# TensorE's outer loop over pairs of head groups, written out as a row of inner loops

## The chip, the cores and the metric

The kernel runs on one core of one Trainium2 chip. Its metric is the device time of one execution in microseconds (us), lower is better. The comparison is between medians of several runs. Beside them stands one execution that the hardware profiler recorded; all rows below are from it.

## What is computed

The input x is [2, 2048, 512] in float32. Four layers follow each other: a low-rank gated update of x, a rotation of pairs of features, a transformer block (16 heads of 32, 2048 tokens, an additive attention bias of [2, 16, 2048, 2048] float32 and a padding mask, then a gated feed-forward of 512 to 2048 to 512), and an expert feed-forward whose weights are picked by an index per sequence. The part that the change touches, cut to what matters:

```python
q = (x @ Wq + bq).reshape(B, S, N_HEAD, HEAD_DIM).transpose(0, 2, 1, 3)
scores = jnp.einsum('bhqd,bhkd->bhqk', q / math.sqrt(HEAD_DIM), k)
scores = scores + attention_bias
scores = jnp.where(src_mask, -jnp.inf, scores.astype(jnp.float32))
probs = jax.nn.softmax(scores, axis=-1).astype(v.dtype)
ctx = jnp.einsum('bhqk,bhkd->bhqd', probs, v)
```

The bias alone is 512 MiB, which the attention reads once.

## The kernel before

The kernel is written engine by engine: each of the five engines (TensorE, VectorE, ScalarE, GpSimd, SyncE) has its own instruction stream with its own loops, and they meet only through semaphores. Between the stages stands a barrier of all engines. The stages are `constants`, `embed`, `project`, `attend`, `mix` and `feeds`.

**The attention** (`attend`). A head group is four heads of one sequence, so there are 8 groups (B * NHG). A group has 16 blocks of 128 queries (NB), and a block has four units, one per head: 128 queries by 2048 keys. Per unit SyncE loads 1 MiB of bias into one of eight buffers `unit`, GpSimd adds the mask to 1920 of its columns (L903), TensorE makes the scores (L924), VectorE adds scores and bias and takes the maximum (L1060), ScalarE takes the exponent (L1001), TensorE turns the result in 128 by 128 squares (L939), ScalarE and VectorE copy them out of PSUM (L1008, L1082), and TensorE multiplies by V (L958). SyncE loads the bias for a buffer once TensorE has turned what was in it, so each load is let go by TensorE two blocks ahead of its use. The loads of K for the next group go out in three blocks of a group (`K_AT`) and at its end.

**TensorE's loops.** Two blocks, that is eight slots of one unit, are one iteration of the inner loop `pairs` (L977); the order within a slot is fixed by hand: scores of unit j, turning of unit j - 2, multiplication by V for unit j - 6. A group is one inner loop of eight iterations. Which of the two sets of K buffers a group reads (`kst[par]`) is fixed when the program is written, so the code of even and odd groups differs. Groups 0 and 1 have inner loops of their own (group 0 starts with two blocks written out). Groups 2 to 7 are run by an outer loop of three iterations (L984), each holding two inner loops, one for an even and one for an odd group. SyncE, VectorE, ScalarE and GpSimd have their own loops, which the change leaves alone.

**The feed-forward layers** (`feeds`) come last. TensorE runs the 8 token groups of the gated layer and then the 8 of the expert layer, each with 192 products into `ff_fp` (L1557) and 192 into `ff_acc` (L1569). In both layers a loop of three iterations of two groups each (L1409 for the gated layer, L1414 for the expert layer) is followed by the last two groups written out. The expert layer also turns its input on TensorE (L1544).

Of the kernel before, what the change touches and what calls it, by code (L numbers as in the profile page):

```python
# [37 lines left out]
B, S, D = 2, 2048, 512  # L38
# [16 lines left out]
NHG = H // HG  # L55
# [711 lines left out]
def attend(k, i, keep, scr):  # L767
# [18 lines left out]
    with ExitStack() as ctx:  # L786
# [59 lines left out]
        with nc.Block() as block:  # L846
# [63 lines left out]
            @block.tensor  # L910
            def _(pe):
                mm = nc.tensor.matmul

                def scores(s, g, par, t, h):
                    n = s * HG + h
                    if h == 0:
                        pe.wait_ge(q_loaded[t], (s // 2) * 64 + 64)
                    pe.wait_ge(k_loaded[h], g * 64 + 64)
                    for half in range(2):
                        pe.wait_ge(added[half], n + 1)  # L920
                        for c in range(2):
                            cols = slice(half * HALF + c * 512, half * HALF + (c + 1) * 512)
                            at = score_ps[half][:, c * 512:(c + 1) * 512]
                            last = mm(at, qst[t][:, h, :], kst[par][h][:, cols], start=True, stop=True)  # L924
                        last.then_inc(score_ready, 1)

                def bank_for(s, idx):
                    n = idx % T_BANKS
                    pe.wait_ge(turn_free[n], s * FILLS[n] + idx // T_BANKS + 1)
                    return turn_ps[n]  # L930

                def turn(s, t, h):
                    pe.wait_ge(exp_done, s * HG + h + 1)
                    src = unit[t * HG + h]
                    for j in range(GRP):
                        at = bank_for(s, h * GRP + j)
                        for kk in range(GRP):
                            keys = slice((j * GRP + kk) * P, (j * GRP + kk + 1) * P)
                            last = nc.tensor.transpose(at[:, kk * P:(kk + 1) * P], src[:, keys], keep.eye[:])  # L939
                        last.then_inc(turned, 1)  # L940

                def turn_inverse(s, t):
                    pe.wait_ge(inv_ready, s + 1)
                    at = bank_for(s, HG * GRP)
                    for h in range(HG):
                        last = mm(at[h * DH:(h + 1) * DH, 0:P], inv_total[:, t, h:h + 1].to_broadcast([P, DH]), keep.eye[:], start=True, stop=True)
                    last.then_inc(inv_turned, 1)

                def weigh(s, t, c):
                    if c == 0:  # L950
                        for n in range(T_BANKS):
                            mine = [idx for idx in range(HG * GRP) if idx % T_BANKS == n]
                            pe.wait_ge(turn_free[n], s * FILLS[n] + len(mine) + 1)
                        pe.wait_ge(normed, s + 1)
                    pe.wait_ge(v_loaded[c], (s // NB) * 16 + 16)
                    for kt in range(c * GRP, (c + 1) * GRP):
                        for h in range(HG):
                            last = mm(out_ps[h * DH:(h + 1) * DH, 0:P], vt[:, kt, h * DH:(h + 1) * DH], probs_t[t][:, h, kt, :],  # L958
                                      start=(kt == 0), stop=(kt == KT - 1))
                    last.then_inc(pv_quarter, 1)  # L960

                def slot(s0, g, par, j, begin, end):

                    if not end:
                        scores(s0 + j // HG, g, par, (j // HG) % 2, j % HG)
                    m = j - LAG
                    if not (begin and m < 0) and not (end and m >= 0):
                        turn(s0 + m // HG, (m // HG) % 2, m % HG)
                    m = j - PV_LAG
                    if not (begin and m < 0) and not (end and m >= 0):  # L970
                        weigh(s0 + m // HG, (m // HG) % 2, m % HG)
                    m = j - LAG - HG + 1
                    if m % HG == 0 and not (begin and m < 0) and not (end and m >= 0):
                        turn_inverse(s0 + m // HG, (m // HG) % 2)

                def pairs(g, par, first):
                    with pe.Fori(first, NB // 2) as it:  # L977
                        for j in range(NU):
                            slot(it * 2 + g * NB, g, par, j, False, False)
                for j in range(NU):  # L980
                    slot(0, 0, 0, j, True, False)
                pairs(0, 0, 1)
                pairs(1, 1, 0)
                with pe.Fori(1, B * NHG // 2) as gp:  # L984
                    for par in range(2):
                        pairs(gp * 2 + par, par, 0)
                for j in range(PV_LAG):
                    slot(BLOCKS, B * NHG, 0, j, False, True)

# [835 lines left out]
```

## Time and profile before

| what | value |
|---|---|
| median of 3 runs | 4524.55 us (4510.57 to 4528.7) |
| the profiled execution, its own time | 4522.06 us |
| its span, first to last instruction | 4520.4 us |
| TensorE busy | 4185.6 us, 93% |
| VectorE / GpSimd / ScalarE busy | 65% / 56% / 48% |
| attention, roughly | 720 to 2815 us of the span |
| feed-forward layers, roughly | 3020 to 4520 us of the span |

Times in the rows are us from the span's start unless marked ns. PE is TensorE's matmul, PEld its weight load, PEldq its sequencer (waits, registers, branches), DVE VectorE, ACT ScalarE, POOL GpSimd. PEclk is the clock that TensorE was granted, as a share of the higher of its two levels: 1.00 is 2.4 GHz, 0.50 is 1.2 GHz. "Busy" is the time covered by instructions; "issue" names a wait for nothing that the profile shows.

### The profile page before, as it was taken

The page shows a single profiled execution, that of the slowest core. Times are in us where ns is not written, and L with a number is a line of the kernel's source. Part 1 is how long each engine was busy: PE and PEld are TensorE (multiplying, and loading weights), DVE is VectorE, ACT ScalarE, POOL GpSimd, SP SyncE. Part 2 cuts the span into 40 slices and gives each one's busy share as a digit, 9 for nine tenths or more (in the row PEclk, how much of TensorE's full clock was granted, in tenths as well). Part 3 has the DMA queues.
Part 4 walks back from the last instruction along what each step waited for, and adds up shares of the span by engine and source line. Part 5 has one row for each costly group of instructions (what it writes and reads, how often), then busy time and mean ns, then how long its engine had stood idle before and what let it go on. Part 6 is the DMA issues. An engine that isn't in the chain of part 4 may idle for free. (4 is left out here: it accounts for less than half of the span.)

```text
span 4520.4 us, 102857 instructions
## 1 busy us (share of the span) xinstructions
PE 4185.6 (93%) x36474; PEld 3338.4 (74%) x36474; DVE 2916.5 (65%) x5906; ACT 2186.7 (48%) x3131; POOL 2526.2 (56%) x1000
## 2 busy tenths in 40 slices
PE   4687996999999999999999999769999999999997
PEld 1344885888888887888878887557777788787886
DVE  5554334999999998999989997644444343334333
ACT  4322113888888887888878887321111111111111
POOL 2033004999999999999999997640000034126312
PEclk9687997999999999999999999889999999999999
DMA  7444558999999999999999996750001012012100
GB/s 244 139 167 177 218 209 275 335 332 333 336 341 335 340 334 322 335 327 349 326 317 334 341 322 222 250 166 29 28 28 56 28 61 75 29 45 83 63 28 28
DMA packets 336620, 938.70 MB, mean 208 GB/s; under 512 B 43410, under 2 KB 141714, under 8 KB 266836
## 3 DMA queue, kind: packets, MB, share of 16 engines
q1 hardware_dynamic: 326884, 904.50, 58.6%
q0 software_dynamic: 9584, 32.25, 2.4%
q8 instruction: 86, 1.41, 0.1%
q14 instruction: 66, 0.54, 0.0%
HBM read 808.70 MB, written 127.93 MB: 207 GB/s over the span
## 5 line engine op out<-in xcount | busy, mean ns | idle before, releaser
L903 POOL TENSOR_TENSOR unit<-unit,mask 128x1920 f32<-128x1920 f32 x512 | 1962.0, 3883 | 414.9 <-DMA unit<-in_bias 332.2
L1060 DVE CUSTOM_DVE_ANT_0 unit<-score_ps,unit 128x1024 f32<-128x1024 f32 x1024 | 1247.8, 1219 | 157.1 <-PE score_ps L924 101.1
L1001 ACT ACTIVATE unit<-unit,neg_max 128x2048 f32<-128x2048 f32 x512 | 1027.8, 2007 | 19.8 <-DVE neg_max L1075 19.8
L939 PE MATMUL turn_ps<-eye,unit 128*128 128x128 f32 x8192 | 999.9, 276 | 0.9 <-ACT unit L1001 0.6
L939 PEld LDWEIGHTS turn_ps<-eye,unit 128*128 128x128 f32 x8192 | 913.3, 142 | 106.5 <-DVE probs_t L1082 31.3
L1008 ACT COPY probs_t<-turn_ps 128x512 f32<-128x512 f32 x1280 | 719.9, 584 | 367.0 <-PE turn_ps L939 367.0
L1557 PE MATMUL ff_fp<-ff_ht,w 128*128 128x512 f32 x3072 | 770.3, 400 | 37.2 <-DVE ff_ht L1664 17.1
L1569 PE MATMUL ff_acc<-w,ff_hid 128*128 128x512 f32 x3072 | 758.9, 396 | 0.0
L1557 PEld LDWEIGHTS ff_fp<-ff_ht,w 128*128 128x128 f32 x3072 | 578.0, 189 | 183.0 <-issue 24.8
L1569 PEld LDWEIGHTS ff_acc<-w,ff_hid 128*128 128x128 f32 x3072 | 577.5, 188 | 140.3
L924 PE MATMUL score_ps<-k_stack,q_stack 128*128 128x512 f32 x2048 | 621.2, 424 | 54.4 <-DVE part_max L1060 24.2
L958 PE MATMUL out_ps<-probs_t,v_tile 128*32 128x128 f32 x16384 | 553.3, 276 | 0.5 <-ACT inv_t L1014 0.5
L1082 DVE COPY probs_t<-turn_ps 128x512 f32<-128x512 f32 x768 | 525.5, 684 | 3.8 <-PE turn_ps L939 3.7
L924 PEld LDWEIGHTS score_ps<-k_stack,q_stack 128*128 128x128 f32 x2048 | 345.7, 189 | 212.3 <-issue 134.6
L1673 DVE CAST ff_hid<-ff_sig 128x512 fp32r<-128x512 f32 x256 | 161.5, 631 | 500.2 <-PE ff_acc L1569 499.6
L958 PEld LDWEIGHTS out_ps<-probs_t,v_tile 128*32 128x32 f32 x16384 | 416.7, 109 | 86.2 <-issue 86.1
L1488 POOL TENSOR_TENSOR ff_res<-ff_res,ff_gate_out 128x2048 f32<-128x2048 f32 x8 | 37.2, 4649 | 635.7 <-DMA ff_res<-x_dram 614.1
L1610 ACT ACTIVATE ff_sig<-ff_fp,ff_gate_b 128x512 f32<-128x512 f32 x128 | 88.2, 690 | 588.7 <-PE ff_fp L1557 586.1
L1607 ACT ACTIVATE ff_sig<-ff_fp,ff_expert_in 128x512 f32<-128x512 f32 x128 | 88.3, 690 | 442.0 <-PE ff_fp L1557 437.0
L1495 POOL TENSOR_TENSOR ff_res<-ff_res,ff_gamma 128x512 f32<-128x512 f32 x32 | 42.3, 1321 | 357.8 <-DVE ff_res L1699 357.8
L1670 DVE SCALAR_TENSOR_TENSOR ff_sig<-ff_fp,ff_gate_in,ff_sig 128x512 f32<-128x512 f32 x128 | 95.9, 749 | 221.9 <-ACT ff_sig L1610 221.9
L1675 DVE TENSOR_TENSOR ff_hid<-ff_sig,ff_hid 128x512 fp32r<-128x512 f32 x256 | 216.4, 845 | 8.8
(201 smaller groups left out, 3273.9 us busy)
## 6 DMA issues: line engine op xcount, KB each, us to landing
unit<-in_bias SPq DMA_DIRECT2D x512, 1024.0 KB, 8.9
mask<-mask_dram SPq DMA_DIRECT2D x128, 512.0 KB, 7.1
q_stack<-q_dram SPq DMA_DIRECT2D x512, 64.0 KB, 4.7
k_stack<-k_dram SPq DMA_DIRECT2D x128, 256.0 KB, 8.0
mask_dram<-mask_bf SPq DMA_DIRECT2D x32, 512.0 KB, 3.6
x2t<-x2t_dram SPq DMA_DIRECT2D x16, 1024.0 KB, 7.8
q_dram<-qk_parts SPq DMA_DIRECT2D x32, 512.0 KB, 2.8
k_dram<-qk_parts SPq DMA_DIRECT2D x32, 512.0 KB, 2.7
```

The lines of the kernel that those rows point to most:

```text
L903: nc.gpsimd.tensor_tensor(unit[u][:, 0:POOLED], unit[u][:, 0:POOLED], mask[r % 2][:, 0:POOLED], ALU.add).then_inc(unit_masked, 1)
L924: last = mm(at, qst[t][:, h, :], kst[par][h][:, cols], start=True, stop=True)
L939: last = nc.tensor.transpose(at[:, kk * P:(kk + 1) * P], src[:, keys], keep.eye[:])
L958: last = mm(out_ps[h * DH:(h + 1) * DH, 0:P], vt[:, kt, h * DH:(h + 1) * DH], probs_t[t][:, h, kt, :], start=(kt == 0), stop=(kt == KT - 1))
L1001: nc.scalar.activation(unit[u][:], unit[u][:], ACT.Exp, bias=neg_max[:, u:u + 1], accum_out=total[:, t, h:h + 1]).then_inc(exp_done, 1)
L1008: nc.scalar.copy(probs_t[t][:, h, j * GRP:(j + 1) * GRP, :].rearrange("p k q -> p (k q)"), turn_ps[idx % T_BANKS][:]).then_inc(turn_free[i ...
L1060: nc.vector.tensor_tensor_reduce(out=unit[u][:, cols], in0=score_ps[half][:], in1=unit[u][:, cols], scale=1.0, scalar=LOWEST, op0=ALU.add, ...
L1082: nc.vector.tensor_copy(probs_t[t][:, h, j * GRP:(j + 1) * GRP, :].rearrange("p k q -> p (k q)"), turn_ps[idx % T_BANKS][:]).then_inc(turn ...
L1557: last = mm(fp[fc % 2][:], keep.w1[w][:, c, fc * P:(fc + 1) * P], ht[n][a][:, c, :], start=(m == 1), stop=(m == 3 * C))
L1569: last = mm(acc[t][:], hid[fc % 2][a][:, tok], keep.w2[w][:, fc, :], start=(fc == 0 and m == 0), stop=(fc == FC - 1 and m == 2))
L1673: nc.vector.tensor_copy(hid[fc % 2][0][:], sig[fc % 2][:]).then_inc(hid_high, 1)
L1675: nc.vector.tensor_tensor(hid[fc % 2][1][:], sig[fc % 2][:], hid[fc % 2][0][:].bitcast(F32), ALU.subtract).then_inc(hid_low, 1)
```

## The change

The outer Python-side construct `Fori(1, 4)` on TensorE goes. In its place the program text holds one inner loop for each of the groups 2 to 7, with the group's number as a constant. With those of groups 0 and 1 that makes eight inner loops in a row. Nothing else of the source differs.

```diff
@@ -981,9 +981,8 @@
                     slot(0, 0, 0, j, True, False)
                 pairs(0, 0, 1)
                 pairs(1, 1, 0)
-                with pe.Fori(1, B * NHG // 2) as gp:
-                    for par in range(2):
-                        pairs(gp * 2 + par, par, 0)
+                for g in range(2, B * NHG):
+                    pairs(g, g % 2, 0)
                 for j in range(PV_LAG):
                     slot(BLOCKS, B * NHG, 0, j, False, True)
```

On TensorE, where group 1's inner loop ends and group 2 begins, the difference of the two programs reads as follows (ISA and REGISTER_ALU are the sequencer's instructions for waits and counters; `score_ps<-k_stack_0,q_stack` is the score product of a unit with the even set of K buffers).

```order
 L977 REGISTER_ALU
 L977 COMPARE_AND_BRANCH
-L984 UNCONDITIONAL_BRANCH
 L977 UNCONDITIONAL_BRANCH
 L977 ISA
-L917 REGISTER_ALU
-L918 ISA
 L920 ISA
 L924 MATMUL score_ps<-k_stack_0,q_stack 128x512 x4
```

The entry of the outer loop is gone, and two instructions per iteration that made waits out of its counter.

On TensorE, where group 3's inner loop ends, the program before compares and jumps back to group 2's code, and the changed one goes on to group 4's own.

```order
 L977 REGISTER_ALU
 L977 COMPARE_AND_BRANCH
-L984 REGISTER_ALU
-L984 COMPARE_AND_BRANCH
+L977 UNCONDITIONAL_BRANCH
+L977 ISA
+L920 ISA
+L924 MATMUL score_ps<-k_stack_0,q_stack 128x512 x4
+L933 ISA
+L929 ISA
+L939 MATMUL turn_ps<-eye,unit 128x128 x4
```

The jump back to L984 is gone; four more inner loops stand in the program instead. UNCONDITIONAL_BRANCH here is the mark of a loop's head.

On TensorE, at the head of the expert layer's loop, the program before has these rows (`ff_fp<-ff_ht,w_0` is the first product of the feed-forward).

```order
L1414 UNCONDITIONAL_BRANCH
L1414 ISA
L1557 MATMUL ff_fp<-ff_ht,w_0 128x512 x2
L1557 MATMUL ff_fp<-ff_ht,w_1 128x512
L1557 MATMUL ff_fp<-ff_ht,w_0 128x512 x2
```

And the changed one, whose lines count one less:

```order
L1413 UNCONDITIONAL_BRANCH
L1413 ISA
L1556 MATMUL ff_fp<-ff_ht,w_0 128x512 x2
L1556 MATMUL ff_fp<-ff_ht,w_1 128x512
L1556 MATMUL ff_fp<-ff_ht,w_0 128x512 x2
```

The rows are the same, and so are all others of the feed-forward; only their place in TensorE's program moves back. The built TensorE program grows from 832,064 to 1,066,688 bytes, at 64 bytes an instruction from 13,001 to 16,667. Of these 120 and 126 are marks that name the target of a jump, so 12,881 and 16,541 are instructions to run: 3,660 more.

## Rows read from the trace of the kernel before

**Rows 1.** The page's busy times: engine, us, share of the span, instructions.

```profile
PE 4185.6 (93%) x36474; PEld 3338.4 (74%) x36474; DVE 2916.5 (65%) x5906; ACT 2186.7 (48%) x3131; POOL 2526.2 (56%) x1000
```

**Rows 2.** Busy time by stage, all engines: attention, then feed-forward; columns in its head.

```profile
core 0: us, PE busy (x) PEld busy (x) DVE busy (x) ACT busy (x) POOL busy (x), PEclk, DMA share, GB/s
720.00:2815.00 2095.00, 2051.61 (x27609) 1702.50 (x27613) 1885.22 (x4095) 1711.37 (x2432) 1962.03 (x512) 0.99 0.97 328
3030.00:4520.00 1490.00, 1449.97 (x6241) 1162.09 (x6239) 593.57 (x867) 227.84 (x338) 322.39 (x274) 0.99 0.13 44
```

**Rows 3.** TensorE in the outer loop's three iterations: stretch, us, PE busy, PEclk, DMA.

```profile
1255.70:1766.70 511.00, 509.15 (x6928) 1.00 0.99 337
1766.70:2287.10 520.40, 512.44 (x6922) 0.99 0.97 331
2287.10:2804.70 517.60, 510.73 (x6924) 0.99 0.91 315
```

**Rows 4.** Branches by line: duration ns min/median/max, first and last start.

```profile
L984 PEldq COMPARE_BRANCH  x3: 76/4518/4839, 1766.7 to 2804.7; - x3
...
L977 PEldq COMPARE_BRANCH  x63: 76/215/238, 805.6 to 2804.4; - x63
...
L1409 PEldq COMPARE_BRANCH  x3: 76/208/215, 3208.6 to 3569.9; - x3
...
L1414 PEldq COMPARE_BRANCH  x3: 83/3597/3761, 3935.9 to 4321.2; - x3
```

**Rows 5.** Timeline of TensorE around 1766: start, us, work, count, idle before.

```profile
1766.11 1.08 PE L958 MATMUL out_ps<-probs_t,v_tile 128*32 128x128 f32 x32
1772.00 2.07 PE L924 MATMUL score_ps<-k_stack,q_stack 128*128 128x512 f32 x4 [4.82 <-issue]
```

**Rows 6.** TensorE after that stall, short stretches; columns as in Rows 3.

```profile
1774.00:1776.00 2.00, 2.00 (x12) 0.50 0.98 262
1776.00:1780.00 4.00, 4.00 (x46) 0.76 0.78 235
1780.00:1785.00 5.00, 5.00 (x70) 1.00 0.74 283
```

**Rows 7.** TensorE's waits in 800 to 1255: who, for whom, us, times, longest.

```profile
PE score_ps L924 <- DVE part_max L1060: 3.9, 4, 1.0
```

**Rows 8.** The same view for 1767 to 2287, the outer loop's second iteration.

```profile
PE score_ps L924 <- issue: 5.0, 2, 4.8
PE score_ps L924 <- DVE part_max L1060: 1.6, 2, 1.2
```

**Rows 9.** DMA queues of the page: the queue's packets, MB, share of 16 engines.

```profile
q8 instruction: 86, 1.41, 0.1%
```

**Rows 10.** That queue in 1515 to 1548, where group 2's loop ends and group 3's begins.

```profile
q8 instruction: 4, 0.07, 0.8%
```

**Rows 11.** The same in 3752 to 3935 (expert loop, first iteration) and 3930 to 4125.

```profile
q8 instruction: 7, 0.11, 0.3%
...
q8 instruction: 9, 0.15, 0.3%
```

**Rows 12.** Timeline of TensorE at the jump at 3935.9, and at the one at 3208.6.

```profile
3939.88 0.79 PE L1557 MATMUL ff_fp<-ff_ht,w 128*128 128x512 f32 x1 [4.24 <-issue]
3942.91 4.63 PE L1557 MATMUL ff_fp<-ff_ht,w 128*128 128x512 f32 x10 [2.24 <-issue]
...
3209.00 3.06 PE L1557 MATMUL ff_fp<-ff_ht,w 128*128 128x512 f32 x12 [0.68 <-PE ff_acc L1569]
```

**Rows 13.** TensorE in single token groups of the expert layer; columns as in Rows 3.

```profile
3844.00:3935.90 91.90, 91.61 (x400) 1.00 0.10 35
3935.90:4037.20 101.30, 94.81 (x400) 0.95 0.10 32
4037.20:4129.10 91.90, 91.61 (x400) 1.00 0.25 78
4129.10:4229.30 100.20, 93.95 (x400) 0.97 0.28 85
```

## The prediction, made before the changed kernel ran

> **What bounds the kernel now.** I read the busy times first [rows 1], then the stages [rows 2], then the stretches around the loop that the change takes out. TensorE leads with 93% of the span. In the attention it is busy for 2051.6 of 2095.0 us, beside a DMA share of 0.97 and 1962 us on GpSimd, so it is the bound, but the bias stream and the masking follow it closely. In the feed-forward it is busy for 1450.0 of 1490.0 us and everything else is far behind. So an idle stretch of TensorE costs its own length in both stages, if the others don't become late in the attention.
>
> The outer loop's three iterations do the same work, 32 blocks each, but take 511.0, 520.4 and 517.6 us [rows 3]. The first is nearly solid (509.15 us busy). The other two begin with a jump back to L984. The loop's three branch instructions took 4839, 4518 and 76 ns: the third is not taken [rows 4]. After the first jump TensorE stood idle for 4.82 us and waited for nothing that the profile shows [rows 5]. Then it ran at 0.50 of its clock, the lower level, and at 0.76 in the next 4 us [rows 6]. The inner loops' 63 branches took 238 ns at most, the gated layer's (L1409) 215 ns. The expert layer's (L1414) took 3761 and 3597 ns when taken [rows 4].
>
> **Which jumps are slow.** A queue of kind "instruction" brought 86 packets and 1.41 MB, so 16 KB a packet [rows 9], which at 64 bytes is 256 instructions. Counted in the trace between branches, an iteration of L1409 is 1596 instructions of TensorE and its sequencer, one of L1414 1675 (2 x 400 products [rows 13], as many weight loads, 75 of the sequencer), one of an inner loop 914 to 918; an iteration of L984 is 1839 instructions of code. The inner loops and L1409 are fast, L1414 and L984 are slow. In the first iteration of L1414, 7 packets came, but 9 around the jump and the second one [rows 11]: after a slow jump the code is brought again. Length alone would put the limit between 1596 and 1675. Packets give a sharper reading. After the slow jump at 3935.9 TensorE did one product, stood idle for 2.24 us more, and went on [rows 12]. The stream there is a register instruction, a weight load, the product: so the packet ends about 3 instructions into L1414's loop. From this one anchor all others follow. L1414's 1675 instructions are 3, then six packets (1536), then 136: 8 packets touched, slow. L1409 begins 3187 instructions earlier, 118 before a packet's end; 118 + 5 x 256 = 1398 leaves 198: 7 packets, fast. L984 touches 8, slow. An inner loop touches 4 or 5. All fit "7 packets stay, 8 don't".
>
> The Trainium skill (Runtime: NRT & Kernel Launch, Instruction fetch mechanics) gives TensorE a store of 128 KiB or 2048 instructions, filled in 16 KiB blocks, and says that a taken branch whose target isn't held must wait for a fetch. Taken by length alone it would let all three loops stay and make this change worth 0; the 4518 ns branch of rows 4 contradicts that. Taken as eight blocks of which one is already the next, it is the count of packets above.
>
> **Term 1, the attention: the two slow jumps go.** Against the clean first iteration the other two are longer by 520.4 - 511.0 = 9.4 and 517.6 - 511.0 = 6.6 us [rows 3], together 16.0 us: idle time, slow clock, and what followed. What replaces the jumps is falling through into new code. That happens already at the changes from group 0 to 1, 1 to 2 and 2 to 3; at the last one, 4 packets came within 33 us [rows 10] beside a DMA share of 0.99, and the stretch has only 1.85 us idle in all [rows 3]. I cost it at nothing; its cover is the fetch of the next packet while one of about 9 us is run. The removed register instructions ran beside the matmuls: nothing.
>
> Not all of the 16.0 us will stay. Each stall let GpSimd and the bias loads run ahead of TensorE, and that lead covers later hiccups of the DMA (a group's K loads delay the bias). With little lead TensorE waited for VectorE, which waited for GpSimd: 3.9 us in 4 waits in the groups 0 and 1 [rows 7], 1.6 us late in the second iteration in spite of the stall before it [rows 8], nothing in the first. So a group costs between 0 and some 2 us of this. For the four groups 4 to 7 I give back 3.5 us, near the mean of these (5.5 us in six groups are 3.7 in four). Term 1: -12.5 us; bounds -16 (nothing given back) and -8.
>
> The Trainium skill (Advanced Engine Details and Errata, Control Flow Timing) prices a compare-and-branch at some 108 ns. By that the three removed ones would be worth 0.3 us; the trace has 9.4 us for two of them and decides.
>
> **Term 2, the expert loop moves to where it is fast.** The changed program has 3,660 more instructions ahead of the feed-forward. That is 14 packets of 256 and 76 more. So L1414's loop no longer begins 3 instructions before a packet's end but 73 behind a packet's start: 183 are left in that packet, 1675 - 183 = 1492 = 5 x 256 + 212, which makes 7 packets. By the count it turns fast. A group of tokens takes 91.9 us there; the two that begin with a slow jump took 101.3 and 100.2 [rows 13]. Gain: 9.4 + 8.3 = 17.7 us, of which 6.5 and 6.2 us are idle time and the rest the slow clock.
>
> **Term 3, the gated loop moves to where it is slow.** It begins 118 - 76 = 42 instructions before a packet's end; 1596 - 42 = 1554 = 6 x 256 + 18. It touches an eighth packet by 18 instructions, so its two taken branches turn slow. The trace of before doesn't have this stall. Bounds: from below the idle time alone, 4.2 us less the 0.68 us that the loop's head waits anyway [rows 12], 3.5; from above the dearer expert jump, 9.4. With 42 instructions in the first packet the second stall of 2.24 us should mostly be hidden behind some 20 products, so I take one idle stretch, 3.5 us, and the slow clock of the expert jumps (9.4 - 5.8 = 3.6 and 8.3 - 5.5 = 2.8, mean 3.2): 6.7 us each. Term 3: +13.4 us (bounds +7 and +18.8).
>
> **Sum.** -12.5 - 17.7 + 13.4 = -16.8 us, or -0.37%. From the profiled execution's 4522.06 (its span and 1.66 us around it): 4505.3. From the median of the runs, 2.5 us higher: 4507.8. I say 4506.
>
> **Rivals.** (a) Length decides, not packets: the limit is between 1596 and 1675, the feed-forward stays as it is. Only term 1: 4510 (profiled) to 4512. For it: it explains rows 4 just as well. Against it: the second idle stretch after a single product. (b) The gated loop stays fast and the expert loop turns fast as well, since 18 instructions are a thin margin for an anchor that is good to a few: -12.5 - 17.7 = -30.2, 4492 to 4494. (c) The attention gives all back: with DMA at 0.97 to 0.99 [rows 2, 3] TensorE arrives earlier at data that isn't there, term 1 is 0: -4.3, 4518 to 4520. Against it: the first iteration ran at TensorE's own pace with a DMA share of 0.99. (d) Slower: an inner loop of the four new ones doesn't stay after all, at its own place in the program. Then each of its 7 taken branches costs what the outer one did, 6.6 to 9.4 us, so 46 to 66 us for one loop: 4552 to 4574. It decides from 8 packets on; 918 instructions touch 5 at most, and four inner loops at four places had no branch over 238 ns [rows 4]. (e) The change doesn't do what it says: TensorE's order stays as it is, and the rows of the difference show the jump gone; nothing left of this rival.
>
> **How the numbers follow.** Forecast 0.50; (a) 0.20; (b) 0.12; (c) 0.12; (d) 0.03; 0.03 for what I don't see, on either side. The likeliest is 4506. The range reaches from (b), 4490, to (c) with a spread of a few us above it, 4521. About 0.5%, 22.6 us, is what a measurement of this kernel can tell from no change. Faster by more: all of (b) and the low tail of the forecast, where term 3 is at its lower bound (-12.5 - 17.7 + 7 = -23.2) or little is given back: 0.12 + 0.10 = 0.22. Slower by more: (d) and half of the unseen, 0.04. The same: 0.74.
>
> **What would show it.** Right: no branch over 300 ns and no idle stretch of 4 us on TensorE in the attention; group pairs 2-3, 4-5, 6-7 of 511 to 514 us each; the expert loop's branch near 210 ns and its groups all near 92 us; the gated loop's two taken branches at 3 to 5 us, with the groups behind them at 95 to 100 us in place of 90.3 (four groups in 3569.9 - 3208.6 = 361.3 us [rows 4]). Wrong in term 1: waits of scores for VectorE of more than 4 us in the groups 4 to 7. Wrong in the packet count: L1409's and L1414's branches as before (a), or L1409's fast and L1414's fast (b). What would upset it all is an inner branch of several us.

## The result, and the profile after

The changed kernel takes 4498.23 us in the median of 8 runs (4489.64 to 4508.8), the kernel before 4522.31 us in 8 runs beside it (4508.61 to 4530.72). The ratio is 0.9951, with a 95% interval of 0.9933 to 0.997: 0.49% faster by the ratio, between 14 and 30 us by its interval, and 24 us by the medians. The forecast was 4506 in a range of 4490 to 4521. The profiled execution of the changed kernel took 4506.16 us, its span is 4504.5 us against 4520.4.

The branch lines of the changed kernel, in the same view as [rows 4] (L1408 and L1413 are the gated and the expert loop, L1409 and L1414 before):

```profile
L977 PEldq FUSED_REGOPS  x63: 103/106/135, 775.4 to 2756.3; - x63
L977 PEldq ALU_OP  x63: 32/32/32, 809.2 to 2787.7; - x63
L977 PEldq COMPARE_BRANCH  x63: 76/208/232, 809.3 to 2787.8; - x63
...
L1408 PEldq COMPARE_BRANCH  x3: 76/3410/3515, 3198.7 to 3570.8; - x3
...
L1413 PEldq COMPARE_BRANCH  x3: 83/226/227, 3936.8 to 4305.3; - x3
```

No branch of the attention takes longer than 232 ns. The gated loop's two taken branches, 208 and 215 ns before, take 3.4 and 3.5 us, and the expert loop's, 3.6 and 3.8 us before, take 0.23 us: the feed-forward has swapped its slow jumps, though no line of it was edited.

TensorE in single token groups of the changed kernel, gated and then expert (columns: stretch, us, PE busy (x), PEclk, DMA share, GB/s):

```profile
3108.50:3198.70 90.20, 89.86 (x384) 1.00 0.10 36
3198.70:3293.80 95.10, 91.40 (x384) 0.98 0.09 34
...
3384.20:3480.50 96.30, 92.42 (x384) 0.96 0.09 34
...
3844.90:3936.80 91.90, 91.62 (x400) 1.00 0.10 35
3936.80:4029.00 92.20, 91.62 (x400) 1.00 0.10 34
...
4121.10:4213.30 92.20, 91.62 (x400) 1.00 0.28 91
```

The two gated groups behind a slow jump are 4.9 and 6.1 us longer than the one ahead, together 11.0. The expert groups that had 101.30 and 100.20 us [rows 13] now have 92.20 each, together 17.1 us less.

The timeline of the changed kernel at the first of the gated jumps:

```profile
3202.26 4.60 PE L1556 MATMUL ff_fp<-ff_ht,w 128*128 128x512 f32 x12 [3.87 <-issue]
3206.70 2.96 PE L1568 MATMUL ff_acc<-w,ff_hid 128*128 128x512 f32 x12
```

TensorE behind this idle stretch, columns as above:

```profile
3203.00:3206.00 3.00, 3.00 (x8) 0.53 0.06 20
3206.00:3210.00 4.00, 4.00 (x19) 1.00 0.90 321
```

One idle stretch of 3.87 us and then twelve products in a row, the first of them near the lower clock level: the second stretch, which followed a single product in [rows 12], isn't there. With 42 instructions left in the first packet the next one arrives in time.

The attention, in the stretches that answer to [rows 3]:

```profile
1253.60:1762.90 509.30, 508.27 (x6920) 1.00 0.99 338
1762.90:2276.90 514.00, 509.69 (x6924) 1.00 1.01 335
2276.90:2787.80 510.90, 508.62 (x6920) 1.00 0.94 319
```

1534.2 us in place of 1549.0, so 14.8 us less in groups 2 to 7. The first pair of groups had no slow jump before and is nevertheless 1.7 us shorter. In single groups of the changed kernel it shows where:

```profile
1253.60:1507.50 253.90, 253.90 (x3468) 1.00 0.98 339
1507.50:1762.90 255.40, 254.38 (x3464) 1.00 0.99 337
```

The first of the two, in which TensorE never waits, takes 253.9 us. In the kernel before no group inside the outer loop was under 255.2. What TensorE waited for in the attention of the changed kernel (1 wait of 1.0 us in groups 2 and 3; the row is for groups 4 and 5):

```profile
PE score_ps L924 <- DVE part_max L1059: 3.6, 4, 1.2
```

So three things are to be told apart: the swap in the feed-forward, the two jumps of the attention, and whatever made every group that doesn't wait 1.3 to 1.5 us shorter.

A fourth stands in no term of the forecast. From the first product of the mix stage to the first of the feed-forward the kernel before takes 181.8 us (from 2834.6 to 3016.4) and the changed one 188.0 (from 2818.1 to 3006.2). What TensorE waited for there, before and after:

```profile
PE mix_op L1289 <- DVE ctx_t L1341: 0.2, 1, 0.2
PE mix_op L1288 <- DVE ctx_t L1340: 6.4, 6, 3.0
```

So the two profiled executions differ by only 15.9 us: 14.8 less in groups 2 to 7, some 6 less in groups 0 and 1 (whose code is unedited, and which vary from 526 to 535 us over all thirteen traces), 5.7 less in the feed-forward, 6.2 more in the mix stage and 4 more ahead of the attention. Why the mix stage is longer isn't shown. It takes 188.3 and 187.1 us in the traces of e11 and e4, 182.5 and 183.7 in those of e2 and e3, and 179.2 to 181.8 in the other eight. The profiled executions of the changed kernel, e2, e3, e4 and e11 all lie 8 to 11 us above their kernels' medians, so it may belong to the execution and not to the kernel.

### The profile page after: what moved, and what is told of

It is laid out like the page before. It is cut to its first block and busy times, and to the rows that moved or that the text cites. A ratio compares the mean times of both kernels' runs of the same rounds, so it can differ in the third digit from the quotient of the medians.

```text
span 4504.5 us, 102751 instructions
## 1 busy us (share of the span) xinstructions
PE 4185.1 (93%) x36474; PEld 3331.2 (74%) x36474; DVE 2922.7 (65%) x5906; ACT 2184.1 (48%) x3131; POOL 2525.7 (56%) x1000
```

## The experiments

All but e4 move code by idle semaphore increments, `sem_inc` on a semaphore that nobody waits for, on TensorE at the start of the mix stage; e9 has them in the attention, e10 in both. "Begins n before a packet's end" counts as in the prediction, from the expert loop's anchor.

### e1: the kernel before with 30 idle increments

```diff
+                for _ in range(30):
+                    pe.sem_inc(pad, 1)
                 pe.wait_ge(consts_loaded, 16 * len(loads))
                 product(0)
```

> The kernel before with 30 idle semaphore increments on TensorE at the start of the mix stage, where TensorE waits 18 us for a load anyway. Only the place of the feed-forward code changes. Packets decide: the gated loop begins 88 and the expert loop 229 instructions before a packet's end, both touch 7 packets; gated branches stay near 210 ns, the expert loop's two taken ones fall from 3.6-3.8 us to near 0.2 us and two expert token groups from 100-101 to 92 us: 17 us faster (4505 where before is 4522). Length decides: nothing changes, 4522, expert branches stay at 3.6 us or more. The outer attention loop's two jumps stay at 4.5 us or more in either case.

Measured: 4505.29 us against 4519.38, ratio 0.9967 (0.9954 to 0.998). Its branch lines (the gated loop's line, then the expert's, is three higher than before):

```profile
L984 PEldq COMPARE_BRANCH  x3: 76/5319/6298, 1764.5 to 2804.0; - x3
...
L1412 PEldq COMPARE_BRANCH  x3: 76/207/215, 3206.5 to 3567.9; - x3
...
L1417 PEldq COMPARE_BRANCH  x3: 76/207/211, 3933.9 to 4302.3; - x3
```

Thirty instructions that do nothing make the kernel 14 us faster by the medians (17 were expected). Both feed-forward loops are fast at once, with lengths unchanged, so length as the rule is out. The outer loop's jumps stay slow.

### e7 and e8: both sides of the edge

The same edit with 54 and with 66 increments.

> The kernel before with 54 increments at the start of the mix stage: the gated loop begins 64 instructions before a packet's end, 4 more than the 60 from which 1596 instructions fit in 7 packets. Packets, with the anchor right to 3 instructions: gated branches fast (0.21 us), expert (205) fast. If the anchor is off by 5 or more in the one direction, the gated loop is slow here.

> The kernel before with 66 increments: the gated loop begins 52 instructions before a packet's end, 8 fewer than 60: 8 packets. Packets: its two taken branches are slow, 3.4 to 3.6 us, expert ones fast. With e7, which differs by 12 idle instructions only, this brackets the boundary. If length decides, e7 and e8 are alike.

Measured, in one run each: 4497.91 and 4515.76 us. A single total says little here, the branches are what counts. The gated loop's branches in e7:

```profile
L1412 PEldq COMPARE_BRANCH  x3: 76/208/215, 3201.4 to 3562.7; - x3
```

and in e8:

```profile
L1412 PEldq COMPARE_BRANCH  x3: 79/3537/3805, 3208.5 to 3580.5; - x3
```

The expert loop's are fast in both (215 and 227 ns at most). Twelve idle instructions decide between 0.2 and 3.5 us. The edge lies between 64 and 52 instructions before a packet's end; the count put it at 60.

### e11: the swap alone

The same edit with 76 increments, the shift that the change itself brings (14 whole packets and 76).

> The kernel before with 76 increments at the start of the mix stage, so that only the feed-forward moves, to where the change puts it: gated loop 42 instructions before a packet's end (8 packets, slow), expert loop 183 (7, fast). Gated branches 3.4 to 3.8 us, expert ones 0.2 us, outer loop's jumps slow as before. The feed-forward is 6 us shorter (17 gained, 11 lost): about 4516, ratio 0.998 to 0.9995.

Measured: 4514.73 us against 4523.05, ratio 0.9988 (0.9976 to 1.0).

```profile
L984 PEldq COMPARE_BRANCH  x3: 76/4979/5584, 1771.6 to 2807.5; - x3
...
L1412 PEldq COMPARE_BRANCH  x3: 79/3767/3800, 3217.4 to 3590.1; - x3
...
L1417 PEldq COMPARE_BRANCH  x3: 76/218/227, 3956.1 to 4324.5; - x3
```

The pattern of the changed kernel's feed-forward, made in the kernel before. From the first product of the feed-forward to the end its trace has 1497.8 us, the kernel before 1504.0. The total, 8 us by the medians and 5 by the ratio, fits these 6 us, though its interval just reaches no change.

### e2: the attention's part alone, first try

The changed kernel with 180 increments at the same place.

> The changed kernel with 180 idle increments on TensorE at the start of the mix stage, so that the feed-forward code stands in its packets as in the kernel before (118 and 3 instructions before a packet's end). This is the attention's part of the change alone. Packets: gated branches near 0.21 us, expert branches 3.6 to 3.8 us, feed-forward as before; the attention's groups 4 to 7 take 1025 us or less in place of 1038; total 10 to 16 us faster than before. If the attention gives all back: 0 to 3 us faster. If the feed-forward's swap had to do with the attention's loop and not with the place: gated slow and expert fast as in the changed kernel.

Measured: 4517.57 us against 4519.38, ratio 0.9994 (0.9983 to 1.0004). 10 to 16 us had been expected; by the total, the attention would have gained nothing. The branches are as expected (gated 216 ns at most, expert 3.8 and 3.9 us). But the timeline at the start of the mix stage in e2 says:

```profile
2838.24 1.19 PE L1289 MATMUL mix_op<-wo,ctx_t 128*128 128x512 f32 x2 [31.09 <-issue]
```

and in the changed kernel:

```profile
2818.14 1.22 PE L1288 MATMUL mix_op<-wo,ctx_t 128*128 128x512 f32 x2 [18.46 <-DMA beta<-in_beta]
```

180 increments don't fit into a wait of 18 us; they made TensorE start 12.6 us late. The experiment carried a cost of its own, as large as what it was to measure.

### e3: both loops fast, first try

The changed kernel with 210 increments.

> The changed kernel with 210 idle increments on TensorE at the start of the mix stage: gated loop 88, expert loop 229 instructions before a packet's end, both 7 packets. Packets: no branch over 300 ns in the feed-forward, gated groups all near 90.3 us and expert ones near 92 us; 11 us faster than the changed kernel and 28 to 35 us faster than before (about 4490). Length, or anything that goes with the program's total size: as the changed kernel, one of the two loops stays slow.

Measured: 4508.93 us against 4519.38, ratio 0.9971 (0.9959 to 0.9982), not the 4490 expected. All feed-forward branches are under 220 ns, as the count of packets wants, and the mix stage starts after 35.69 us idle, 17.2 us more than in the changed kernel. The 30 increments more than in e2 added 4.6 us, so about 0.15 us each.

### e6: the attention's part alone, without that cost

One iteration of the mix stage's loop is written out, which moves what is behind it by that much useful code, and 50 increments are enough for the rest:

```diff
+                for _ in range(50):
+                    pe.sem_inc(pad, 1)
                 pe.wait_ge(consts_loaded, 16 * len(loads))
                 product(0)
-                with pe.Fori(1, NG) as g:
+                turn_h(0)
+                product(1)
+                with pe.Fori(2, NG) as g:
```

> The attention's part of the change alone, this time without e2's cost at the mix stage's start: attention loops written out, one mix iteration written out and 50 increments, gated loop 118 and expert loop 3 instructions before a packet's end as in the kernel before. Expert branches 3.6 us or more, gated ones 0.21 us. The attention is 12 to 17 us shorter and so is the whole: 4503 to 4508, ratio 0.996 to 0.9975. If the attention gave the gain back: ratio 0.999 or more.

Measured: 4505.41 us against 4522.96, ratio 0.996 (0.9946 to 0.9973): 17.6 us by the medians, 12 to 24 by the interval. The expert loop's taken branches are slow as before, 3.3 and 3.8 us. Groups 4 to 7 in e6:

```profile
1762.30:2016.30 254.00, 254.00 (x3468) 1.00 0.99 339
2016.30:2271.30 255.00, 254.52 (x3468) 1.00 0.97 338
2271.30:2525.30 254.00, 253.98 (x3468) 1.00 1.00 339
2525.30:2779.50 254.20, 254.14 (x3464) 1.00 0.86 303
```

and the same groups in the kernel before:

```profile
1766.50:2029.20 262.70, 257.07 (x3464) 0.99 0.95 328
2029.20:2286.90 257.70, 255.36 (x3469) 1.00 0.99 334
2286.90:2549.20 262.30, 256.24 (x3468) 0.99 0.96 328
2549.20:2804.40 255.20, 254.40 (x3464) 1.00 0.87 302
```

e6 and e11 are the two halves of the change: 17.6 + 8.3 = 25.9 us by medians, beside 24.1 us for the whole. The other way round, the whole less e11 leaves 24.1 - 8.3 = 15.8 us for the attention. The iteration written out in e6 is an edit of its own; in the trace its mix stage takes 180.0 us beside 181.8 before, so it brings little.

The traces give the same quantity without the totals. Groups 2 to 7 take 1545.8 to 1550.2 us in the five kernels with two jumps (before, e1, e7, e8, e11; mean 1547.8) and 1527.7 to 1539.3 us in the five with neither a jump nor an added increment there (after, e2, e3, e5, e6; mean 1532.1). The difference of the means is 15.7 us.

### e4: one slow jump in place of two

The edit is shown against the kernel before.

```diff
-                with pe.Fori(1, B * NHG // 2) as gp:
+                with pe.Fori(1, B * NHG // 2 - 1) as gp:
                     for par in range(2):
                         pairs(gp * 2 + par, par, 0)
+                for g in range(B * NHG - 2, B * NHG):
+                    pairs(g, g % 2, 0)
```

> The outer loop keeps two iterations (groups 2 to 5), groups 6 and 7 are written out: one slow jump in place of two. Attention: one branch of 4.5 to 4.8 us at the start of group 4, none at group 6; groups 4 and 5 take 7 to 9 us more than twice 255.5, groups 6 and 7 near 511. Feed-forward by packets: gated loop 76 and expert loop 217 instructions before a packet's end, both 7 packets, both fast without any padding: 17 us. Together 22 to 26 us faster than before (about 4498). Length: only the 6 to 8 us of one jump.

Measured: 4492.67 us against 4519.38, ratio 0.9938 (0.9924 to 0.9953). The outer loop's one taken branch took 4.7 us, and all feed-forward branches are 211 ns or less. With less of the loop written out and no idle instruction its total can't be told from the changed kernel's: it keeps one jump, but its feed-forward happens to stand well and takes 1487.0 us where the changed kernel's takes 1498.3.

### e5: both loops fast, without the cost

e6 with 60 increments in place of 50.

> The changed kernel with the feed-forward moved without the cost that e3's 210 increments had (TensorE started the mix stage 17 us late there): one iteration of the mix stage's loop written out and 60 increments, which the 18 us wait at the stage's start should hide. Gated loop 108, expert loop 249 instructions before a packet's end. Packets: all feed-forward branches under 300 ns, the mix stage begins 18 to 19 us after the attention ends, 11 us faster than the changed kernel, about 4488, 0.75% under before. If moving the code is not what counts: no better than the changed kernel.

Measured: 4485.38 us against 4522.96, ratio 0.9908 (0.9895 to 0.9922). This version beats both kernels: 0.92% under before, where the changed kernel is 0.49% under. The gated loop accounts for 11 us of the difference between the two; the changed kernel's longer mix stage, 188.0 us beside 180.0 in e5, may have to do with the rest. The mix stage starts on time in e5:

```profile
2817.23 1.22 PE L1289 MATMUL mix_op<-wo,ctx_t 128*128 128x512 f32 x2 [18.58 <-DMA beta<-in_beta]
```

Its page counts fewer packets on the instruction queue than [rows 9], since nothing is brought twice:

```profile
q8 instruction: 65, 1.06, 0.1%
```

### e9: pauses in the place of the jumps

e5 with its 60 increments moved into the attention:

```diff
                 for g in range(2, B * NHG):
+                    if g in (4, 6):
+                        for _ in range(30):
+                            pe.sem_inc(idle, 1)
                     pairs(g, g % 2, 0)
```

> Kernel e5 with its 60 idle increments taken from the start of the mix stage and put on TensorE in the attention: 30 before group 4 and 30 before group 6, where the kernel before had its slow jumps. An increment took about 0.17 us in e2 and e3, so each pause is near 5 us, the length of a slow jump's idle stretch. Feed-forward places as in e5, all fast. If a pause of TensorE costs its length plus the slow clock behind it, as the jumps did: 7 to 7.5 us each, 14 to 15 us slower than e5 (about 4499). If a jump cost only what is special to fetching code: less than 10 us slower. If the attention gives time back to pauses (they build a lead): 5 us slower or less.

Measured: 4497.92 us against 4523.05, ratio 0.9944 (0.9931 to 0.9957), 12.5 us above e5 by medians, 0.36% or 16 us by the ratios. The timeline of e9 at the first pause, and the groups 4 and 5:

```profile
1776.40 1.22 PE L924 MATMUL score_ps<-k_stack,q_stack 128*128 128x512 f32 x2 [4.46 <-issue]
```

```profile
1771.20:2031.20 260.00, 255.54 (x3468) 0.99 0.96 331
2031.20:2285.10 253.90, 253.89 (x3464) 1.00 0.97 339
```

The clock right behind the pause:

```profile
1776.40:1779.00 2.60, 2.60 (x8) 0.50 1.05 227
```

An idle stretch of 4.46 us cost its group 260.0 - 253.9 = 6.1 us; the other (4.47 us) cost 7.3. No code was brought again here (65 packets, as in e5), so a slow jump costs what a pause of TensorE costs here: its length, and 1.6 to 2.8 us for the lower clock behind it. What the lead of the bias stream is worth stays open. Groups 5 and 7 take 253.9 us each, and in groups 4 to 7 TensorE waited for VectorE for only 0.2 us, which speaks for a lead that helps. The total, 12.5 or 16 us beside the 13.4 of the two groups, doesn't show it, but group 3, ahead of the first pause, took 261.5 us in this trace and blurs it.

### e10: one sequencer instruction more per iteration

```diff
                     with pe.Fori(first, NB // 2) as it:
+                        if g >= 2:
+                            pe.sem_inc(idle, 1)
                         for j in range(NU):
```

> Kernel e5 with one idle increment more on TensorE at the head of each iteration of the inner loops of groups 2 to 7 (48 in all; the feed-forward stands as in e5). In the trace of before, the time from the inner branch to the first weight load behind it is 0.80 to 0.91 us in the nested loop and 0.65 us in the loops whose group number is a constant, and a group without waits takes 255.4 and 253.9 us. Theory: sequencer instructions at the head of an iteration are not hidden, so the removed register instructions were worth about 1.45 us a group, 8.7 us in all. Then each of these 48 increments costs 0.1 to 0.17 us: groups 2 to 7 at 255 to 256 us, the whole 5 to 8 us slower than e5. If such instructions run beside the matmuls, as predicted: groups at 253.9 and no difference.

Measured: 4484.39 us against 4523.05, ratio 0.9914 (0.9899 to 0.9928). The expected 5 to 8 us don't show in the total: it is 1 us lower than e5's by the medians, 3 us higher by the ratios, and 5 us is within both intervals. The groups 4 to 7 in the trace of e10 can:

```profile
1766.00:2021.10 255.10, 254.47 (x3468) 1.00 0.99 338
2021.10:2276.10 255.00, 254.35 (x3468) 1.00 1.01 338
2276.10:2531.20 255.10, 254.52 (x3468) 1.00 0.99 337
2531.20:2786.00 254.80, 254.32 (x3466) 1.00 0.86 302
```

All four sit at 255.0 where an undisturbed group without the increment takes 253.9. The time from an inner branch's start to the next weight load of the scores (median over a group, worked out from the two records' starts) is 649 ns in groups 0 and 1 of the kernel before and 805 to 816 in its groups 2 to 7; 648 to 649 in the changed kernel's groups 0 to 3; 754 to 800 in groups 2 to 7 of e10. e4 has both forms in one program: 803 to 816 ns in groups 2 to 5, which it still runs in the outer loop, and 654 and 648 in groups 6 and 7, which it writes out. What stands between, in the kernel before (L917 is the line of the wait for Q, L977 that of the loop):

```profile
L917 PEldq ALU_OP  x24: 36/36/36, 1256.3 to 2517.8; - x24
...
L977 PEldq FUSED_REGOPS  x63: 103/200/211, 771.8 to 2772.8; - x63
```

The ALU_OP stands in the even groups; the odd ones have a FUSED_REGOPS of 37 ns on L917 in its place. The changed kernel has neither at the head, and its FUSED_REGOPS on L977 take 106 ns in the median where these take 200. That is 0.16 us at the head of an iteration, 1.3 us a group. In e10 the increment also changed what stands around it: the 106 ns of L977 became a MOVE of 29 ns and a FUSED_REGOPS of 108 ns on L917, so the 0.11 us belong to this whole head and not to the increment alone.

The place of the code matters at the head too. In groups 4 to 7 of the changed kernel the time is 668, 771, 649 and 667 ns. Group 5's is 771 to 786 in the changed kernel, e2, e3, e5 and e6, with the register instructions of its neighbours, and 648 in e9, where 30 more instructions stand ahead of it. What holds it up in the one place isn't shown.

## Why the prediction was right, and where it wasn't

**The likeliest case came: the swap, by packets.** The branch times are as forecast on all four loops (3 to 5 us on the gated loop's two taken ones, near 0.2 us on the expert's). e1 rules out length, e7 and e8 bracket the edge around the counted 60. Rival (a) falls with e1, rival (b) with the changed kernel itself: the 18 instructions in the eighth packet were enough. Rival (d) didn't happen, 232 ns is the longest inner branch. In all thirteen kernels the feed-forward's branches follow the count: 3.3 to 3.9 us where a loop touches 8 packets, 0.23 us at most where it touches 7. So do their times from the first product of the feed-forward to the end: 1486.4 to 1487.0 us with both loops fast (e1, e3, e4, e5, e7, e9, e10), 1503.6 to 1504.0 with the expert loop slow (before, e2, e6), 1496.9 to 1498.3 with the gated one slow (after, e8, e11). That is 17.1 and 11.0 us by the means.

The Trainium skill (Runtime: NRT & Kernel Launch, Instruction fetch mechanics) speaks of blocks of 256 instructions and of a fetch for a jump whose target lies outside the current window of two pages. The packets of 16 KB agree with the blocks. The two pages, which the prediction put as a target that isn't held, don't agree with the traces, and the measurement decides: loops that touch 7 packets jump back within 0.23 us. That 7 of the store's 8 blocks serve a loop is a reading of these counts; the runs show the edge itself only for the loop of 1596 instructions.

**Term 2** (forecast -17.7 us): the trace has -17.1 in the two groups. **Term 3** (forecast +13.4, bounds 7 and 18.8): the trace has +11.0. One idle stretch, not two, was right; the slow clock behind it was oversized. I took it from the expert jumps, which have two stretches; behind the single stretch it costs 4.9 - 3.2 = 1.7 and 6.1 - 3.4 = 2.7 us (idle 3.87 and 4.07 less the usual 0.68).

**Term 1** (forecast -12.5 us, bounds -8 and -16). The pair of traces has -14.8, the means of five and five traces -15.7, the whole change less e11 -15.8, and e6 -17.6 with 12 to 24 by its interval. So it was undersized by some 3 us and came out at the edge of its bounds. Two of its steps were off, in opposite directions.

The first is one sentence: "The removed register instructions ran beside the matmuls: nothing." They don't run beside them at the head of an iteration, where TensorE's sequencer is only some 30 instructions ahead of the engine (counted at a branch's start) and those are short. I took the outer loop's first iteration, 511.0 us, for the floor, but it carries them as well; the floor is 2 x 253.9 = 507.8. Over six groups at 1.3 to 1.5 us that is 8 to 9 us that the sum lacked. That they cost this at the head is shown by e4 and the traces; that their removal shortens the whole by as much isn't. e10 puts 1.1 us a group back on the floor, but its groups 2 to 7 take 1532.2 us, the mean of the five kernels without jumps, and its total can't be told from e5's.

The second is **what was given back**, 3.5 us in the forecast. Six groups at the floor are 1523.4 us; the five kernels without jumps are above it by 4.3 to 15.9 us, 8.7 in the mean. The recorded waits for VectorE point the same way, but are smaller. In the attention (800 to 2800 us) they are 5.5, 1.7, 1.0, 2.4 and 3.2 us in the five traces with two jumps (before, e1, e11, e7, e8) and 5.6, 7.2, 9.6, 6.9, 1.6 and 0.8 us in the six without jumps (after, e2, e3, e5, e6, e10). The means are 2.8 and 5.3, and the traces overlap. So the lower floor and the larger loss nearly cancel: 16.0 + 8.4 - 8.7 = 15.7 us, with 8.4 for six groups at 255.3 in place of 253.9. That a forecast with neither came within 3 us of it is luck. Rival (c), everything given back, is out by e6. e2 would have confirmed it wrongly, if only its total had been read.

**The sum.** With -15.7 for term 1 it is -15.7 - 17.1 + 11.0 = -21.8 us, with e6's figure -23.7, beside 24.1 us in the medians and 22 by the ratio. The forecast of -16.8 was short by 5 to 7 us: term 1 was 3 to 5 us too small and term 3 took away 2 us too much. The range was wide enough to hold that. The profiled execution's 4506.16 us, close to the forecast 4505.3, is no confirmation: it lies above the median of the changed kernel, and groups 0 and 1 and the mix stage, for which the forecast had no term, have their part in it. The direction and the places were right, the size was a third short.

**Open.** Groups 3, 6 and 7 of the changed kernel take 255.4 to 255.5 us where the same code takes 253.9 in other groups. Their recorded waits are 1.0 us in group 3 and, in 6 and 7 together, 0.9 us for VectorE and 1.3 us for K. Some 0.5 us in group 3 and 0.8 us in the other two are left over and weren't followed further. So are the mix stage's 6 us, the head of group 5, and what the removed register instructions are worth in the total.

## What to carry to other kernels

Look at the duration of each taken branch of the engine that sets the time: a loop whose code doesn't stay on the chip shows as a branch of several us, and whether a loop of some 1600 TensorE instructions stays depends on where it begins. An edit that only makes code longer or shorter can therefore make another stage, untouched, faster or slower, here by 11 to 17 us; count packets for every long loop behind the edit, and compare those stages in the trace before crediting the edit. And at the head of a tight loop the register work of a loop counter isn't free, even on an engine that is busy for 99% of the time.

## What the runs showed that I had not expected

Thirty instructions that do nothing, put where TensorE waits anyway, made the kernel 14 us faster (ratio 0.9967). An idle increment on TensorE's semaphore is recorded as 51 ns in e9, but 60 of them in two rows made idle stretches of 4.46 us, about 0.15 us each. Register instructions at the head of an iteration cost a group of 254 us 1.3 us, though TensorE was busy for 509.15 of 511.0 us in [rows 3]: what "busy" covers there isn't all work.
